# Softmax attention: turned scores on 32-row tiles in place of turned probabilities

## The chip, the cores and the metric

One Trainium2 chip, one of its cores. The metric is the device time of one execution in microseconds (us), the median of several runs.

## The reference, cut to what matters

A chain of layers on eight images of 16 x 16 pixels with 32 channels: a deformable convolution, a block of small convolutions, a linear attention, a spectral mixer, a softmax attention and a layer of experts. The change touches the softmax attention alone. After the images are taken as eight batches of 256 tokens:

```python
t = t + _L3_attn_ref(_ln_t(t), L3_attn_Wq, ...)      # _ln_t: each token less its mean, over its deviation

q = input_data @ Wq.T + bq                           # D = 32, and k, v alike
energy = jnp.einsum('btd,bsd->bts', q, k) / scale    # scale = sqrt(32)
attn = jax.nn.softmax(energy, axis=-1)
return jnp.einsum('bts,bsd->btd', attn, v)
```

## The kernel before, in words

The work is one program written out by hand for five engines: TensorE, VectorE, ScalarE, GpSimd, and SyncE for transfers. Each engine takes its own list in order, and semaphores tie the lists together. Whatever stands behind a waiting instruction on its engine waits too.

The eight batches are numbered b = 2 bq + b2, with bq in 0 to 3 and b2 in 0 or 1. In the channel layout the partitions are (bq, 32 channels) and the columns (b2, 256 tokens), so that a 32-partition strip holds the channels of two batches.
The softmax attention before the change, by the lines of the profile:

- VectorE sums the mixer's result into tT (L767) and normalises the tokens (L723 to L739), with a square root on ScalarE (L978) between. Meanwhile TensorE runs 22 small keep-alive matmuls on constant data (L1038). Four transposes bring the tokens to channels (L1327), and ScalarE copies them to nA (L982).
- TensorE projects queries (L1334), keys (L1335) and values (L1337). ScalarE copies the queries in four strips into q_sel, where each of the four slots holds one strip and zeros elsewhere (L1002), so that a matmul over all 128 partitions sees one batch. VectorE copies keys (L772) and values (L774).
- For each batch, scores3 (L1349) makes the scores with queries on partitions; VectorE takes the row maximum (L788) and scales and negates it (L789). ScalarE takes the exponentials, two of 256 columns, each with its row sum accumulated (L1016).
- turn3 (L1360) transposes the four 128 x 128 blocks of probabilities; ScalarE copies the even batches to SBUF (L1009), VectorE the odd ones (L784). values3 (L1370) multiplies them with the values. TensorE's order is written out: turn3(b), scores3(b + 3), values3(b - 1).
- VectorE divides by the sums (L795, L799), adds to tT (L802) and normalises for the experts.

The fills on GpSimd touched by the change stand far ahead, behind the deformable convolution (from L440): hid_pad, a column of ones, q_sel (L443), then u_hi and u_lo (L445). At that time VectorE and TensorE work through the block of small convolutions in a chain; its relu is L647. In other places the prediction compares with L1130 and L1180, matmuls whose outputs of 32 partitions lie on four column tiles.

Of the kernel before, what the change touches and what calls it, by code (L numbers as in the profile page):

```python
# [69 lines left out]
def conv_attn_hybrid(nc, x_in, early_in, deform_in, select_in, cblock_in, mix_in, spec_in, m_plus_in, m_minus_in,  # L70
                     xproj_dram, taps_dram, out):
    ctx = ExitStack()
    with ctx:
# [157 lines left out]
        def quadrant(x, q):  # L231
# [11 lines left out]
        val3 = sb("val3", [P, NB * BQ, C])  # L243
        mx3 = sb("mx3", [P, B, TH])
        nm3 = sb("nm3", [P, B, TH])
        pr3 = sb("pr3", [P, B, TH, T])
        den3 = sb("den3", [P, NB * BQ])
        rden3 = sb("rden3", [P, NB * BQ])
        prT = sb("prT", [P, 2, TH * TH * P])
# [71 lines left out]
        s3_ps, nm3_ready, pr3_ready, prT_ps, prT_even, prT_odd, pv3_ps = (  # L321
            sem("s3_ps"), sem("nm3_ready"), sem("pr3_ready"), sem("prT_ps"), sem("prT_even"), sem("prT_odd"), sem("pv3_ps"))
# [84 lines left out]
        def _(pool):  # L407
# [35 lines left out]
            nc.gpsimd.memset(q_sel[:], 0.0).then_inc(q_zero, 1)  # L443
            for u in (u_hi, u_lo):
                nc.gpsimd.memset(u[:].bitcast(F32), 0.0).then_inc(shift_zero, 1)  # L445
# [5 lines left out]
        def _(dve):  # L451
# [320 lines left out]
            V.tensor_scalar(k3[:], PS[:, 3, :], m_("bk3"), None, ALU.add).then_inc(k3_ready, 1)  # L772
            dve.wait_ge(v3_ps, 1)
            V.tensor_tensor(val3[:].rearrange("t (n q) c -> t n q c", q=BQ),  # L774
                            PS[:, 0, :].rearrange("t (n q c) -> t n q c", q=BQ, c=C),
                            m_("bv3").rearrange("t (q c) -> t q c", c=C).unsqueeze(1).broadcast_to([P, NB, BQ, C]),
                            ALU.add).then_inc(val3_ready, 1)

            def copy_prT(b):
                if b % 2:  # L780
                    dve.wait_ge(prT_ps, b + 1)
                    if b >= 2:
                        dve.wait_ge(pv3_ps, b - 1)
                    V.tensor_copy(prT[:, 1, :], PS[:, 2, :]).then_inc(prT_odd, 1)  # L784

            for b in range(B):
                dve.wait_ge(s3_ps, b + 1)
                step(V.tensor_reduce(mx3[:, b, :], PS[:, 4 + b % 4, :].rearrange("t (h s) -> t h s", h=TH), AX.X, ALU.max))  # L788
                V.tensor_scalar(nm3[:, b, :], mx3[:, b, :], -float(C) ** -0.5, None, ALU.mult).then_inc(nm3_ready, 1)  # L789
                if b >= 2:  # L790
                    copy_prT(b - 2)
            copy_prT(B - 2)
            copy_prT(B - 1)
            dve.wait_ge(pr3_ready, TH * B)
            step(V.reciprocal(rden3[:], den3[:]))  # L795
            dve.wait_ge(pv3_ps, B)
            for b2 in range(B2):
                cols = slice(b2 * N // 2, (b2 + 1) * N // 2)
                last = V.tensor_tensor(by_token(att3[:, cols]), by_token(PS[:, (3, 0)[b2], 0:N // 2]),  # L799
                                       rden3[:, b2 * half:(b2 + 1) * half].unsqueeze(2).broadcast_to([P, half, C]), ALU.mult)  # L800
            step(last)
            step(V.tensor_tensor(tT[:], tT[:], att3[:], ALU.add))  # L802
# [52 lines left out]
        def _(act):  # L855
# [141 lines left out]
            token_std(1)  # L997
            copy_nA(0)
            act.wait_ge(q3_ps, 1)
            for bq in range(BQ):  # L1000
                ch = slice(bq * C, (bq + 1) * C)
                A.activation(q_sel[ch, bq, :], PS[ch, 2, :], ACT.Identity, bias=m_("bq3")[ch, :]).then_inc(q3_ready, 1)  # L1002

            def copy_prT(b):
                if b % 2 == 0:
                    act.wait_ge(prT_ps, b + 1)
                    if b >= 2:
                        act.wait_ge(pv3_ps, b - 1)
                    A.activation(prT[:, 0, :], PS[:, 1, :], ACT.Copy).then_inc(prT_even, 1)  # L1009

            for b in range(B):
                act.wait_ge(nm3_ready, b + 1)
                bq, b2 = divmod(b, B2)
                for h in range(TH):
                    n = (b2 * TH + h) * BQ + bq
                    A.activation(pr3[:, b, h, :], PS[:, 4 + b % 4, h * T:(h + 1) * T], ACT.Exp, bias=nm3[:, b, h:h + 1],  # L1016
                                 scale=float(C) ** -0.5, accum_out=den3[:, n:n + 1]).then_inc(pr3_ready, 1)
                if b >= 2:
                    copy_prT(b - 2)
            copy_prT(B - 2)  # L1020
            copy_prT(B - 1)
# [11 lines left out]
        def _(pe):  # L1033
# [289 lines left out]
            def to_channels(v):  # L1323
                keep_clock(22)
                pe.wait_ge(tok_normed, NB + v + 1)
                for n in range(NB):
                    last = M.transpose(PS[:, 1, n * P:(n + 1) * P], tok_n[:, n * P:(n + 1) * P], e_("ident"))  # L1327
                last.then_inc(nA_ps, 1)
                keep_clock(3)
                pe.wait_ge(nA_ready, v + 1)  # L1330
# [5 lines left out]
            for n in range(NB):  # L1336
                last = M.matmul(PS[:, 0, n * P:(n + 1) * P], nA[:, n * P:(n + 1) * P], m_("v3"), start=True, stop=True)  # L1337
            last.then_inc(v3_ps, 1)
            keep_clock(1)
            pe.wait_ge(k3_ready, 1)  # L1340

            def scores3(b):
                bq, b2 = divmod(b, B2)
                o = b2 * T
                pe.wait_ge(q3_ready, bq + 1)
                if b >= 4:
                    pe.wait_ge(pr3_ready, TH * (b - 3))
                for h in range(TH):
                    last = M.matmul(PS[:, 4 + b % 4, h * T:(h + 1) * T], q_sel[:, bq, o + h * P:o + (h + 1) * P], k3[:, o:o + T],  # L1349
                                    start=True, stop=True)  # L1350
                last.then_inc(s3_ps, 1)

            def turn3(b):
                pe.wait_ge(pr3_ready, TH * (b + 1))
                if b >= 2:
# [235 lines left out]
```

## Time and profile before

| what | us |
|---|---|
| median of 3 runs | 403.61 |
| the three runs | 404.0, 402.99, 403.61 |
| span of the profiled execution | 403.0 |
| TensorE (matmuls) busy | 369.6 |
| VectorE, ScalarE, GpSimd busy | 261.4, 191.7, 91.9 |

The span goes from the first to the last instruction of one execution. No time of its own is listed for that execution beside the span. Busy time of pipelined matmuls includes their tails, so a full row says that TensorE always had something in flight. "PE" is TensorE, "PEld" its weight loads, "DVE" VectorE, "ACT" ScalarE, "POOL" GpSimd. In the busy time by stretch the engines stand in the order PE, PEld, DVE, ACT, POOL, and the number after them is the mean granted TensorE clock, where 1.00 is 2.4 GHz and 0.50 is 1.2 GHz.

### The profile page before, as it was taken

How to read it: one execution, taken by the hardware profiler on the slowest of the kernel's cores; microseconds unless marked ns; L12 is line 12 of the kernel's file. 1: busy time of each engine (PE TensorE's matmuls, PEld its weight loads, DVE VectorE, ACT ScalarE, POOL GpSimd, SP SyncE). 2: the span in 40 equal slices, each digit the busy share in tenths (PEclk: the TensorE clock that was granted, in tenths of full speed). 3: DMA queues.
4: the chain of work that ended last, by engine and by line, in shares of the span. 5: the costliest groups of instructions: out<-in, count | busy, mean ns of one | idle time of the engine just before them, and what ended most of it. 6: DMA issues, size and time to landing. Idle time of an engine off the chain costs nothing.

```text
span 403.0 us, 5914 instructions
## 1 busy us (share of the span) xinstructions
PE 369.6 (92%) x2212; PEld 264.1 (66%) x2212; DVE 261.4 (65%) x451; ACT 191.7 (48%) x357; POOL 91.9 (23%) x70
## 2 busy tenths in 40 slices
PE   8992799799999999999999997989399999999996
PEld 8561456356455555656565556768399999979886
DVE  4358389888999856666666624345926981545676
ACT  2372766658576675867767510017000621167220
POOL 5046245563224222231313206000700000000000
PEclk9996689999999999999999999999756999899999
DMA  7222100002330000010000108900000000000000
GB/s 276 79 26 69 35 1 2 0 2 87 97 116 18 0 28 26 2 46 2 26 28 9 39 0 211 124 11 2 0 0 2 0 2 2 0 2 0 2 0 28
DMA packets 24396, 14.08 MB, mean 35 GB/s; under 512 B 20720, under 2 KB 21872, under 8 KB 24112
## 3 DMA queue, kind: packets, MB, share of 16 engines
q1 hardware_dynamic: 24368, 13.70, 13.5%
q8 instruction: 18, 0.29, 0.3%
q14 instruction: 10, 0.08, 0.1%
HBM read 11.20 MB, written 2.49 MB: 34 GB/s over the span
## 4 chain that ended last, share of the span: by engine, by line
PE 66%; DVE 21%; ACT 7%; issue 3%; SPq 2%; DMA 1%; DVEq 0%; POOL 0%; ACTq 0%; POOLq 0%
PE PS L1117 8%; PE PS L1130 7%; PE PS L1308 7%; PE PS L1121 6%; PE PS L1118 6%; PE PS L1038 6%; PE PS L1107 5%; DVE prod L569 4%; PE PS L1186 3%; DVE q_sel L689 2%; PE PS L1263 2%; PE PS L1172 2%; DVE mhat L564 2%; PE PS L1370 2%; PE PS L1095 1%
## 5 line engine op out<-in xcount | busy, mean ns | idle before, releaser
L569 DVE TENSOR_TENSOR prod<-PS,hat_x 128x512 f32<-128x512 f32 (+1 forms) x160 | 96.0, 632 | 15.6 <-PE PS L1121 15.1
L422 POOL TENSOR_TENSOR mhat_lo<-mhat,mhat_hi 128x512 fp32r<-128x512 f32 (+1 forms) x40 | 49.0, 1226 | 122.1 <-ACT mhat_hi L923 102.8
L1117 PE MATMUL PS<-mhat_hi,img_hi 128*128 128x512 f32 (+1 forms) x160 | 71.0, 444 | 1.5 <-DVE prod L569 1.1
L1121 PE MATMUL PS<-mhat_lo,img_hi 128*128 128x512 f32 (+1 forms) x160 | 60.8, 380 | 0.0
L1118 PE MATMUL PS<-mhat_hi,img_lo 128*128 128x512 f32 (+1 forms) x160 | 60.7, 379 | 0.0
L1117 PEld LDWEIGHTS PS<-mhat_hi,img_hi 128*128 128x128 f32 x160 | 30.6, 191 | 41.4 <-DVE prod L569 24.5
L1038 PE MATMUL PS<-idle 128*128 128x128 f32 x360 | 51.4, 303 | 1.0 <-POOL idle L408 1.0
L1038 PEld LDWEIGHTS PS<-idle 128*128 128x128 f32 x360 | 49.2, 217 | 3.4 <-issue 2.2
L564 DVE TENSOR_TENSOR mhat<-hat_y,PS 128x512 f32<-128x512 f32 (+1 forms) x40 | 25.3, 632 | 35.1 <-ACT hat_y L905 35.1
L1130 PE MATMUL PS<-prod,deform 128*32 128x512 f32 (+1 forms) x320 | 39.2, 562 | 1.7 <-ACT x_tok L929 1.1
L901 ACT ACTIVATE abs_y<-PS 128x512 f32<-128x512 f32 (+1 forms) x40 | 22.2, 554 | 31.6 <-PE PS L1107 31.6
L1107 PE MATMUL PS<-rows,select 73*128 73x512 bf16 (+1 forms) x120 | 31.7, 374 | 3.8 <-ACT rows L893 1.6
L1121 PEld LDWEIGHTS PS<-mhat_lo,img_hi 128*128 128x128 f32 x160 | 30.6, 191 | 6.1 <-POOL mhat_lo L422 0.4
L1118 PEld LDWEIGHTS PS<-mhat_hi,img_lo 128*128 128x128 f32 x160 | 31.0, 194 | 4.6 <-issue 1.9
L923 ACT ACTIVATE mhat_hi<-mhat 128x512 fp32r<-128x512 f32 (+1 forms) x40 | 23.6, 589 | 17.0 <-DVE mhat L564 17.0
L905 ACT ACTIVATE hat_y<-abs_y 128x512 f32<-128x512 f32 (+1 forms) x40 | 23.5, 589 | 1.3
L893 ACT ACTIVATE rows<-PS 73x1024 bf16<-73x1024 bf16 (+1 forms) x24 | 18.9, 792 | 10.7 <-PE PS L1095 10.7
L916 ACT ACTIVATE hat_x<-abs_x 128x512 f32<-128x512 f32 (+1 forms) x40 | 22.9, 572 | 0.0
L911 ACT ACTIVATE abs_x<-PS 128x512 f32<-128x512 f32 (+1 forms) x40 | 21.5, 538 | 0.0
L1107 PEld LDWEIGHTS PS<-rows,select 73*128 73x128 bf16 x120 | 8.8, 101 | 17.9 <-issue 8.4
L978 ACT ACTIVATE tok_v<-tok_v 128x16 f32<-128x16 f32 x3 | 0.6, 216 | 39.7 <-DVE tok_v L727 39.7
L1095 PE MATMUL PS<-select,parts 128*73 128x128 bf16 x144 | 12.7, 230 | 6.3 <-DVE parts L557 6.3
(275 smaller groups left out, 552.4 us busy)
## 6 DMA issues: line engine op xcount, KB each, us to landing
img<-m_plus_dram SPq DMA_DIRECT2D x16, 128.0 KB, 2.8
img<-m_minus_dram SPq DMA_DIRECT2D x16, 128.0 KB, 2.8
taps<-taps_dram SPq DMA_DIRECT2D x16, 120.0 KB, 4.4
cblock<-cblock_dram SPq DMA_DIRECT2D x1, 1585.5 KB, 10.0
mix<-mix_dram SPq DMA_DIRECT2D x1, 1462.0 KB, 7.1
taps_dram<-img SPq DMA_DIRECT2D x4, 256.0 KB, 2.1
taps_dram<-img SPq DMA_DIRECT2D x4, 224.0 KB, 2.3
deform<-deform_dram SPq DMA_DIRECT2D x1, 788.5 KB, 6.4
```

The source lines that it names most:

```text
L422: nc.gpsimd.tensor_tensor(mhat_lo[:, q % NBUF, 0:w], mhat[:, q % 2, 0:w], mhat_hi[:, q % NBUF, 0:w].bitcast(F32), ALU.subtract).then_inc(m ...
L564: V.tensor_tensor(mhat[:, q % 2, 0:w], hat_y[:, 0:w], PS[:, REP_M, 0:w], ALU.mult).then_inc(mhat_ready, 1)
L569: V.tensor_tensor(prod[:, q % 2, c, 0:w], PS[:, S1 + (GC * q + c) % NS1, 0:w], hat_x[:, q % NBUF, 0:w], ALU.mult).then_inc(prod_ready, 1)
L905: A.activation(hat_y[:, 0:w], abs_y[:, 0:w], ACT.Relu, bias=1.0, scale=-1.0).then_inc(hat_y_ready, 1)
L923: A.activation(mhat_hi[:, q % NBUF, 0:w], mhat[:, q % 2, 0:w], ACT.Copy).then_inc(mhat_hi_ready, 1)
L1038: M.matmul(PS[:, bank, 0:P], idle[:], idle[:], start=True, stop=True)
L1107: last = M.matmul(PS[:, bank, 0:w], s_(name)[0:ROWS, :], rows[:, b % 2, o:o + w], start=True, stop=True)
L1117: M.matmul(o, img_hi[:, b, c, :], mhat_hi[:, q % NBUF, 0:w], start=True, stop=False)
L1118: M.matmul(o, img_lo[:, b, c, :], mhat_hi[:, q % NBUF, 0:w], start=False, stop=False)
L1121: M.matmul(o, img_hi[:, b, c, :], mhat_lo[:, q % NBUF, 0:w], start=False, stop=True).then_inc(s1_ready, 1)
L1130: last = M.matmul(PS[c * C:(c + 1) * C, ACC, 0:w], d_("pick_g"), prod[:, q % 2, c, 0:w], start=(k == 0), stop=(k == NCH - 1))
L1308: last = M.matmul(PS[:, BLOCK_BANK[x], 0:B * (t1 - s0)], w, u[:, :, at:at + t1 - s0], start=(u is u_hi and i == 0), stop=(u is u_lo and i ...
```

## The change

The scores are computed twice: with queries on partitions, from which only the maximum is taken, and with keys on partitions, whose exponentials go to the value matmul as they are. Batches go in pairs (2g, 2g + 1) of the new order ORDER3, which share b2 and lie on two neighbouring strips of 32 partitions; their matmuls name those 32 partitions alone, one after the other. The maxima of a pair, kept in column bq x 32 of a zeroed tile mx3, are turned by a matmul against the identity, copied by ScalarE to one row per batch, and subtracted in PSUM by a matmul of that row with a row of -1. The exponentials are then one instruction of 512 columns per batch, without a row sum; a column of ones beside the values (val3 now has 33 columns) gives the denominator. q3 takes the buffer q_exp and is copied in two halves, the keys too. ScalarE loads the exponential table by a small dummy activation behind the square root. GpSimd gets three fills ahead of those of u_hi and u_lo. TensorE's order per round g becomes turn_max(g), values3(g - 1), less_max(g), scores3(g + 2), turned3(g + 1). The division and the sum into tT go by halves. One keep-alive matmul ahead of the scores is dropped, and the 22 behind the attention write another bank.

```diff
+q3 = q_exp
+val3 = sb("val3", [P, NB * BQ, C + 1])
+mx3 = sb("mx3", [P, B2, TH, P])
+mx3_rows = sb("mx3_rows", [P, B2, T])
+minus = sb("minus", [P, P])
+ORDER3 = [(b2, bq) for b2 in range(B2) for bq in range(BQ)]
+PAIRS3 = len(ORDER3) // 2
...
+nc.gpsimd.memset(mx3[:], 0.0).then_inc(mx3_zero, 1)
+nc.gpsimd.memset(minus[:], -1.0).then_inc(ones3_set, 1)
+nc.gpsimd.memset(val3[:, :, C:C + 1], 1.0).then_inc(ones3_set, 1)
...
 dve.wait_ge(k3_ps, 1)
-V.tensor_scalar(k3[:], PS[:, 3, :], m_("bk3"), None, ALU.add).then_inc(k3_ready, 1)
+for b2 in range(B2):
+    cols = slice(b2 * T, (b2 + 1) * T)
+    V.tensor_scalar(k3[:, cols], PS[:, 3, cols], m_("bk3"), None, ALU.add).then_inc(k3_ready, 1)
+def row_max(i):
+    b2, bq = ORDER3[i]
+    if i == 0:
+        dve.wait_ge(mx3_zero, 1)
+    dve.wait_ge(s3_ps, i + 1)
+    V.tensor_reduce(mx3[:, b2, :, bq * C], PS[:, i % 4, :].rearrange("t (h s) -> t h s", h=TH), AX.X,
+                    ALU.max).then_inc(mx3_ready, 1)
+row_max(0)
+row_max(1)
 dve.wait_ge(v3_ps, 1)
-V.tensor_tensor(val3[:].rearrange("t (n q) c -> t n q c", q=BQ),
-                PS[:, 0, :].rearrange("t (n q c) -> t n q c", q=BQ, c=C),
+V.tensor_tensor(val3[:, :, 0:C].rearrange("t (n q) c -> t n q c", q=BQ),
+                PS[:, 6, :].rearrange("t (n q c) -> t n q c", q=BQ, c=C),
                 m_("bv3").rearrange("t (q c) -> t q c", c=C).unsqueeze(1).broadcast_to([P, NB, BQ, C]),
                 ALU.add).then_inc(val3_ready, 1)
...
-for b in range(B):
-    dve.wait_ge(s3_ps, b + 1)
-    step(V.tensor_reduce(mx3[:, b, :], PS[:, 4 + b % 4, :].rearrange("t (h s) -> t h s", h=TH), AX.X, ALU.max))
-    V.tensor_scalar(nm3[:, b, :], mx3[:, b, :], -float(C) ** -0.5, None, ALU.mult).then_inc(nm3_ready, 1)
-    if b >= 2:
-        copy_prT(b - 2)
...
 for b2 in range(B2):
+    dve.wait_ge(pv3_ps, b2 + 1)
     cols = slice(b2 * N // 2, (b2 + 1) * N // 2)
-    last = V.tensor_tensor(by_token(att3[:, cols]), by_token(PS[:, (3, 0)[b2], 0:N // 2]),
-                           rden3[:, b2 * half:(b2 + 1) * half].unsqueeze(2).broadcast_to([P, half, C]), ALU.mult)
-step(last)
-step(V.tensor_tensor(tT[:], tT[:], att3[:], ALU.add))
+    num = PS[:, 6 + b2, 0:half * (C + 1)].rearrange("t (n c) -> t n c", c=C + 1)
+    part = rden3[:, b2 * half:(b2 + 1) * half]
+    step(V.reciprocal(part, num[:, :, C]))
+    step(V.tensor_tensor(by_token(att3[:, cols]), num[:, :, 0:C],
+                         part.unsqueeze(2).broadcast_to([P, half, C]), ALU.mult))
+    step(V.tensor_tensor(tT[:, cols], tT[:, cols], att3[:, cols], ALU.add))
 
...
 token_std(1)
+A.activation(unread[:], bn_std[:], ACT.Exp)
 copy_nA(0)
 act.wait_ge(q3_ps, 1)
-for bq in range(BQ):
-    ch = slice(bq * C, (bq + 1) * C)
-    A.activation(q_sel[ch, bq, :], PS[ch, 2, :], ACT.Identity, bias=m_("bq3")[ch, :]).then_inc(q3_ready, 1)
...
-for b in range(B):
-    act.wait_ge(nm3_ready, b + 1)
-    bq, b2 = divmod(b, B2)
-    for h in range(TH):
-        n = (b2 * TH + h) * BQ + bq
-        A.activation(pr3[:, b, h, :], PS[:, 4 + b % 4, h * T:(h + 1) * T], ACT.Exp, bias=nm3[:, b, h:h + 1],
-                     scale=float(C) ** -0.5, accum_out=den3[:, n:n + 1]).then_inc(pr3_ready, 1)
-    if b >= 2:
-        copy_prT(b - 2)
...
+for b2 in range(B2):
+    cols = slice(b2 * T, (b2 + 1) * T)
+    A.activation(q3[:, cols], PS[:, 2, cols], ACT.Identity, bias=m_("bq3")).then_inc(q3_ready, 1)
+for g in range(PAIRS3):
+    b2, bq = ORDER3[2 * g]
+    pair = slice(bq * C, (bq + 2) * C)
+    act.wait_ge(mx3_ps, g + 1)
+    A.activation(mx3_rows[pair, b2, :], PS[pair, 2 * (g % 2), 0:T], ACT.Copy).then_inc(mx3_rows_ready, 1)
+    for j in range(2):
+        act.wait_ge(sT3_ps, 2 * g + j + 1)
+        A.activation(pr3[:, 2 * g + j].rearrange("s h t -> s (h t)"), PS[:, 4 + j, :], ACT.Exp,
+                     scale=float(C) ** -0.5).then_inc(pr3_ready, 1)
...
 def to_channels(v):
-    keep_clock(22)
+    keep_clock(22, 4 if v else 7)
     pe.wait_ge(tok_normed, NB + v + 1)
     for n in range(NB):
         last = M.transpose(PS[:, 1, n * P:(n + 1) * P], tok_n[:, n * P:(n + 1) * P], e_("ident"))
...
 M.matmul(PS[:, 2, :], m_("q3"), nA[:], start=True, stop=True).then_inc(q3_ps, 1)
 M.matmul(PS[:, 3, :], m_("k3"), nA[:], start=True, stop=True).then_inc(k3_ps, 1)
 for n in range(NB):
-    last = M.matmul(PS[:, 0, n * P:(n + 1) * P], nA[:, n * P:(n + 1) * P], m_("v3"), start=True, stop=True)
+    last = M.matmul(PS[:, 6, n * P:(n + 1) * P], nA[:, n * P:(n + 1) * P], m_("v3"), start=True, stop=True)
 last.then_inc(v3_ps, 1)
-keep_clock(1)
-pe.wait_ge(k3_ready, 1)
-def scores3(b):
-    bq, b2 = divmod(b, B2)
+def members(g):
+    return [(2 * g + j, j, *ORDER3[2 * g + j]) for j in range(2)]
+def scores3(g):
+    b2 = ORDER3[2 * g][0]
+    pe.wait_ge(q3_ready, 1 if g == 0 else B2)
+    pe.wait_ge(k3_ready, 1 if g == 0 else B2)
+    if g >= 2:
+        pe.wait_ge(mx3_rows_ready, g - 1)
     o = b2 * T
-    pe.wait_ge(q3_ready, bq + 1)
-    if b >= 4:
-        pe.wait_ge(pr3_ready, TH * (b - 3))
     for h in range(TH):
-        last = M.matmul(PS[:, 4 + b % 4, h * T:(h + 1) * T], q_sel[:, bq, o + h * P:o + (h + 1) * P], k3[:, o:o + T],
+        for i, j, _, bq in members(g):
+            ch = slice(bq * C, (bq + 1) * C)
+            last = M.matmul(PS[:, i % 4, h * T:(h + 1) * T], q3[ch, o + h * P:o + (h + 1) * P], k3[ch, o:o + T],
+                            start=True, stop=True)
+            if h == TH - 1:
+                last.then_inc(s3_ps, 1)
+def turned3(g):
+    for i, j, b2, bq in members(g):
+        if g >= 1:
+            pe.wait_ge(pr3_ready, i - 1)
+    for h in range(TH):
+        for i, j, b2, bq in members(g):
+            ch, o = slice(bq * C, (bq + 1) * C), b2 * T
+            M.matmul(PS[:, 4 + j, h * T:(h + 1) * T], k3[ch, o + h * P:o + (h + 1) * P], q3[ch, o:o + T],
+                     start=(h == 0), stop=False)
+def turn_max(g):
+    _, _, b2, bq = members(g)[0]
+    pair = slice(bq * C, (bq + 2) * C)
+    pe.wait_ge(mx3_ready, 2 * g + 2)
+    for h in range(TH):
+        last = M.matmul(PS[pair, 2 * (g % 2), h * P:(h + 1) * P], mx3[:, b2, h, pair], e_("ident"),
                         start=True, stop=True)
-    last.then_inc(s3_ps, 1)
-def turn3(b):
-    pe.wait_ge(pr3_ready, TH * (b + 1))
-    if b >= 2:
-        pe.wait_ge((prT_even, prT_odd)[b % 2], b // 2)
-    for s in range(TH):
+    last.then_inc(mx3_ps, 1)
+def less_max(g):
+    pe.wait_ge(mx3_rows_ready, g + 1)
+    for i, j, b2, bq in members(g):
+        row = slice(bq * C, bq * C + 1)
         for h in range(TH):
-            o = (s * TH + h) * P
-            last = M.transpose(PS[:, 1 + b % 2, o:o + P], pr3[:, b, h, s * P:(s + 1) * P], e_("ident"))
-    last.then_inc(prT_ps, 1)
-def values3(b):
-    bq, b2 = divmod(b, B2)
-    pe.wait_ge((prT_even, prT_odd)[b % 2], b // 2 + 1)
-    for h in range(TH):
-        n = h * BQ + bq
-        for s in range(TH):
-            o = (s * TH + h) * P
-            last = M.matmul(PS[:, (3, 0)[b2], n * C:(n + 1) * C], prT[:, b % 2, o:o + P],
-                            val3[:, (b2 * TH + s) * BQ + bq, :], start=(s == 0), stop=(s == TH - 1))
-    last.then_inc(pv3_ps, 1)
-for b in range(3):
-    scores3(b)
-pe.wait_ge(val3_ready, 1)
-for b in range(B):
-    turn3(b)
-    if b + 3 < B:
-        scores3(b + 3)
-    if b >= 1:
-        values3(b - 1)
-values3(B - 1)
+            last = M.matmul(PS[:, 4 + j, h * T:(h + 1) * T], minus[row, :], mx3_rows[row, b2, :],
+                            start=False, stop=(h == TH - 1))
+        last.then_inc(sT3_ps, 1)
+def values3(g):
+    for i, j, b2, bq in members(g):
+        pe.wait_ge(pr3_ready, i + 1)
+        for h in range(TH):
+            n = h * BQ + bq
+            for s in range(TH):
+                last = M.matmul(PS[:, 6 + b2, n * (C + 1):(n + 1) * (C + 1)], pr3[:, i, s, h * P:(h + 1) * P],
+                                val3[:, (b2 * TH + s) * BQ + bq, :], start=(s == 0), stop=(s == TH - 1))
+    if g % (PAIRS3 // B2) == PAIRS3 // B2 - 1:
+        last.then_inc(pv3_ps, 1)
+scores3(0)
+turned3(0)
+scores3(1)
+pe.wait_ge(ones3_set, 2)
+for g in range(PAIRS3):
+    turn_max(g)
+    if g == 1:
+        pe.wait_ge(val3_ready, 1)
+    if g >= 1:
+        values3(g - 1)
+    less_max(g)
+    if g + 2 < PAIRS3:
+        scores3(g + 2)
+    if g + 1 < PAIRS3:
+        turned3(g + 1)
+values3(PAIRS3 - 1)
 
```

## Rows read from the trace of the kernel before

**Rows 1.** Busy time by stretch: span, then each engine's busy us (instructions), clock granted
```profile
290.70:304.90 14.20, 14.20 (x59) 13.48 (x59) 4.37 (x8) 0.00 (x0) 0.00 (x0) 0.50 0.00 0
344.30:347.60 3.30, 3.30 (x31) 3.30 (x31) 0.81 (x2) 0.74 (x2) 0.00 (x0) 1.00 0.00 0
347.60:351.20 3.60, 3.60 (x19) 3.60 (x19) 3.21 (x5) 0.00 (x0) 0.00 (x0) 0.53 0.00 0
...
361.90:376.90 15.00, 14.96 (x117) 14.34 (x118) 7.22 (x17) 10.18 (x33) 0.00 (x0) 1.00 0.00 0
```

**Rows 2.** The chain that ended last, 355 to 379 (start, us)
```profile
359.48 1.28 ACT L1016
...
375.03 1.88 PE PS L1370 x16
377.00 0.77 DVE att L799 x2
377.79 0.70 DVE tT L802
```

**Rows 3.** The timeline of TensorE in the softmax attention (start, us recorded)
```profile
357.33 1.05 PE L1337 MATMUL PS<-mix,nA 128*128 128x128 f32 x8
...
358.44 2.75 PE L1349 MATMUL PS<-k,q_sel 128*128 128x256 f32 x12
...
365.38 0.63 PE L1360 MATMUL PS<-early,pr 128*128 128x128 f32 x4
...
365.86 1.03 PE L1349 MATMUL PS<-k,q_sel 128*128 128x256 f32 x4
...
366.72 0.97 PE L1370 MATMUL PS<-val,prT 128*128 128x32 f32 x8
...
367.53 0.63 PE L1360 MATMUL PS<-early,pr 128*128 128x128 f32 x4
```

**Rows 4.** The timeline of TensorE where matmuls lie on column tiles
```profile
154.85 1.07 PE L1130 MATMUL PS<-prod,deform 128*32 128x512 f32 x8
155.85 0.50 PE L1117 MATMUL PS<-mhat_hi,img_hi 128*128 128x512 f32 x1
...
238.22 0.38 PE L1180 MATMUL PS<-xproj,deform 128*32 128x256 f32 x1
238.23 0.40 PE L1180 MATMUL PS<-mxy,deform 128*32 128x256 f32 x1
```

**Rows 5.** Groups by line, 353 to 378.6: busy us, mean ns of one | idle before
```profile
L1016 ACT ACTIVATE pr<-PS,nm 128x256 f32<-128x256 f32 x16 | 7.4, 473 | 3.0 <-DVE nm L789 3.0
...
L788 DVE TENSOR_REDUCE mx<-PS 128x2 f32<-128x512 f32 x8 | 5.5, 690 | 4.3 <-PE PS L1349 4.3
...
L1009 ACT ACTIVATE prT<-PS 128x512 f32<-128x512 f32 x4 | 2.4, 602 | 0.6 <-PE PS L1360 0.6
...
L795 DVE RECIPROCAL rden<-den 128x16 f32<-128x16 f32 x1 | 0.2, 241 | 0.0
```

**Rows 6.** The timeline of GpSimd and VectorE after the first block
```profile
242.34 1.81 POOL L443 MEMSET q_sel<- 128x2048 f32 x1
...
244.09 2.02 POOL L445 MEMSET u_hi<- 128x2304 f32 x1
244.24 2.02 DVE L647 TENSOR_SCALAR relu<-lin 128x256 f32<-128x256 f32 x1
246.05 2.16 POOL L445 MEMSET u_lo<- 128x2304 f32 x1
...
248.16 0.29 DVE L647 TENSOR_SCALAR relu<-lin 128x256 f32<-128x256 f32 x1
```

**Rows 7.** The timeline behind the mixer: keep-alive matmuls and normalised tokens
```profile
347.63 6.75 PE L1038 MATMUL PS<-idle 128*128 128x128 f32 x44
...
352.21 0.69 DVE L739 TENSOR_TENSOR tok_n<-tok_c,tok_r 128x512 f32<-128x512 f32 x1
```

More of the change, by code:

```diff
@@ L242, in conv_attn_hybrid @@
         k3 = sb("k3", [P, N])
-        val3 = sb("val3", [P, NB * BQ, C])
-        mx3 = sb("mx3", [P, B, TH])
-        nm3 = sb("nm3", [P, B, TH])
+        q3 = q_exp
[3 more added lines that the diff above has]
+        minus = sb("minus", [P, P])
         pr3 = sb("pr3", [P, B, TH, T])
-        den3 = sb("den3", [P, NB * BQ])
         rden3 = sb("rden3", [P, NB * BQ])
-        prT = sb("prT", [P, 2, TH * TH * P])
+        ORDER3 = [(b2, bq) for b2 in range(B2) for bq in range(BQ)]
+        PAIRS3 = len(ORDER3) // 2
         att3 = sb("att3", [P, N])
@@ L320, in conv_attn_hybrid @@
             sem("k3_ready"), sem("val3_ready"))
-        s3_ps, nm3_ready, pr3_ready, prT_ps, prT_even, prT_odd, pv3_ps = (
-            sem("s3_ps"), sem("nm3_ready"), sem("pr3_ready"), sem("prT_ps"), sem("prT_even"), sem("prT_odd"), sem("pv3_ps"))
+        s3_ps, mx3_zero, mx3_ready, mx3_ps, mx3_rows_ready, sT3_ps, pr3_ready, pv3_ps, ones3_set = (
+            sem("s3_ps"), sem("mx3_zero"), sem("mx3_ready"), sem("mx3_ps"), sem("mx3_rows_ready"), sem("sT3_ps"),
+            sem("pr3_ready"), sem("pv3_ps"), sem("ones3_set"))
         router_ps, gate_logit, gate_exp, expert_ps, expert_read, moe_ps, moe_ready = (
@@ L777, in _ @@
                             ALU.add).then_inc(val3_ready, 1)
-            def copy_prT(b):
-                if b % 2:
-                    dve.wait_ge(prT_ps, b + 1)
-                    if b >= 2:
-                        dve.wait_ge(pv3_ps, b - 1)
-                    V.tensor_copy(prT[:, 1, :], PS[:, 2, :]).then_inc(prT_odd, 1)
-            for b in range(B):
-                dve.wait_ge(s3_ps, b + 1)
-                step(V.tensor_reduce(mx3[:, b, :], PS[:, 4 + b % 4, :].rearrange("t (h s) -> t h s", h=TH), AX.X, ALU.max))
-                V.tensor_scalar(nm3[:, b, :], mx3[:, b, :], -float(C) ** -0.5, None, ALU.mult).then_inc(nm3_ready, 1)
-                if b >= 2:
-                    copy_prT(b - 2)
@@ L792, in _ @@
[L792 to L796, printed above, removed]
+            for i in range(2, len(ORDER3)):
+                row_max(i)
             for b2 in range(B2):
+                dve.wait_ge(pv3_ps, b2 + 1)
                 cols = slice(b2 * N // 2, (b2 + 1) * N // 2)
-                last = V.tensor_tensor(by_token(att3[:, cols]), by_token(PS[:, (3, 0)[b2], 0:N // 2]),
-                                       rden3[:, b2 * half:(b2 + 1) * half].unsqueeze(2).broadcast_to([P, half, C]), ALU.mult)
@@ L997, in _ @@
             token_std(1)
+            A.activation(unread[:], bn_std[:], ACT.Exp)
             copy_nA(0)
             act.wait_ge(q3_ps, 1)
-            for bq in range(BQ):
-                ch = slice(bq * C, (bq + 1) * C)
-                A.activation(q_sel[ch, bq, :], PS[ch, 2, :], ACT.Identity, bias=m_("bq3")[ch, :]).then_inc(q3_ready, 1)
-            def copy_prT(b):
-                if b % 2 == 0:
-                    act.wait_ge(prT_ps, b + 1)
-                    if b >= 2:
-                        act.wait_ge(pv3_ps, b - 1)
-                    A.activation(prT[:, 0, :], PS[:, 1, :], ACT.Copy).then_inc(prT_even, 1)
-            for b in range(B):
-                act.wait_ge(nm3_ready, b + 1)
-                bq, b2 = divmod(b, B2)
-                for h in range(TH):
-                    n = (b2 * TH + h) * BQ + bq
-                    A.activation(pr3[:, b, h, :], PS[:, 4 + b % 4, h * T:(h + 1) * T], ACT.Exp, bias=nm3[:, b, h:h + 1],
-                                 scale=float(C) ** -0.5, accum_out=den3[:, n:n + 1]).then_inc(pr3_ready, 1)
-                if b >= 2:
-                    copy_prT(b - 2)
-            copy_prT(B - 2)
-            copy_prT(B - 1)
+            for b2 in range(B2):
[10 more added lines that the diff above has]
+                                 scale=float(C) ** -0.5).then_inc(pr3_ready, 1)
             token_std(2)
@@ L1351, in scores3 @@
-                last.then_inc(s3_ps, 1)
-            def turn3(b):
-                pe.wait_ge(pr3_ready, TH * (b + 1))
-                if b >= 2:
-                    pe.wait_ge((prT_even, prT_odd)[b % 2], b // 2)
-                for s in range(TH):
-                    for h in range(TH):
-                        o = (s * TH + h) * P
-                        last = M.transpose(PS[:, 1 + b % 2, o:o + P], pr3[:, b, h, s * P:(s + 1) * P], e_("ident"))
-                last.then_inc(prT_ps, 1)
```

## The prediction, made before the result was known

> **What bounds the kernel now.** I began with the windows over the second half. The softmax attention, from its first score matmul at 358.44 to the sum into tT at 378.49, takes 20.0 us, and from 361.9 to 376.9 TensorE is busy 14.96 of 15.00 us at a granted clock of 1.00, the 2.4 GHz level, while ScalarE works 10.2 and VectorE 7.2 [rows 1]. So TensorE bounds the stage, and the reader should ask of every new instruction what it adds there. The chain of waits agrees: it leaves TensorE only for ScalarE's table load at the start (1.28) and for VectorE at the end, the two divisions (0.77) and the sum (0.70) [rows 2]. The timeline then gives the price list. One turn of the old loop (one batch) is 365.38 to 367.53, 2.15 us: four transposes 0.48, the scores 0.86 (two matmuls of 256 columns, two records each, so 0.215 a record), the values 0.81 (eight records, 0.10 each, the spacing of the 128-column transposes, though only 32 columns stream). A result is there some 0.17 after the next group may start (recorded 1.03 against a spacing of 0.86) [rows 3].
>
> **What goes.** The 32 transposes (8 x 0.48 = 3.8 us of TensorE), the eight copies of the turned probabilities, the eight small negations, the 16 accumulator reads, the four query copies (two half-length ones take their place), one keep-alive matmul ahead of the scores. Only the transposes lie on the bound. The table load moves to the earlier normalisation, where ScalarE waits for the next transposes anyway; it was on the path only for the first probabilities [rows 2].
>
> **What comes, per pair of batches.** Scores, now two 32-row tiles side by side; the turned scores, the same again; two small matmuls that turn the maximum; four one-row matmuls of 256 columns that subtract it; the values unchanged (16 records, 1.62). What does a tile of 32 rows cost? The trace has no row tile. Its nearest rows are column tiles: eight records of 512 columns on four tiles take 1.00 us from start to next start, where one after the other they would take 8 x 0.43 = 3.4, and two tiles fed in runs of four records start 0.01 apart [rows 4]. So a pair's group of eight 256-column records costs 0.86 if two tiles run together, 1.72 if they do not; I take 0.86, since the column tiles come within 0.14 of perfect. Less than 0.86 is excluded by the columns of one tile. Those 0.14 are also my only price for changing between tiled and whole-array work: 0 to 0.15 a change, and I take 0.15 (0.10 before the values). Turning the maximum is four records of 128 columns, 0.43 by the transposes. The Trainium skill, TensorE: Matmul & The Clock Gate, section "Measured speedup vs the span model", reports 3.07x for four row tiles at 512 columns rather than four. Taken as 1.30 times the time for two tiles as well (an estimate from that page), eight groups on the path would add 8 x 0.26 = 2.1 us, and the sum below would give 409.1; no run here shows it yet.
>
> **The new order, step by step.** The value projections still end at 357.33 + 0.86 = 358.19 [rows 3]; one change, and the scores start at 358.34, as now. The key and query copies, now halved (0.47 by the 256-column exponentials, [rows 5]), are ready by then. Scores of pair 0, turned scores, scores of pair 1: 3 x 0.86, change 0.15, 361.07. The first two maxima (0.17 + 2 x 0.69 after the scores, [rows 5]) are there at 360.75, so TensorE is the later one. Turning 0.43, latency 0.17, ScalarE's copy of 64 rows 0.47 by the same row, then the subtraction 0.86: 363.0. From here a round repeats three times. The two exponentials of 512 columns follow the subtraction: 0.17 + 2 x 0.60 = 1.37 (between 0.47 and twice that; nearest is the 512-column copy from PSUM at 0.602 [rows 5]). Ahead of them in TensorE's queue stand only the next scores, 0.86, so TensorE waits 0.51 (in the last round, which has no scores, 1.37); queued behind that wait is everything else. Then turned scores 0.86, change 0.15, turning 0.43, change 0.10, values 1.62 (they hide the row copy), change 0.15, subtraction 0.86. A round is 5.54 us for two batches, against 4.30 now; three end at 379.6. Last comes one exponential (0.77), its values and those of its partner, 1.62: 382.0, seen by VectorE at 382.1. The first half of the division and sum is hidden; the second is the reciprocal 0.24, division 0.38, half a sum some 0.40, gaps 0.1: 383.2, against 378.49. The stage **loses 4.7 us**.
>
> The three new fills on GpSimd stand ahead of the fills of u_hi and u_lo, and this is far away in time but on the path. Today a VectorE relu that begins at 244.24, 0.29 elsewhere, lasts 2.02, because the fill of u_hi holds it from 244.09; it ends 0.15 after that fill, before u_lo's fill is through [rows 6]. With the change the fill it meets is that of mx3, a quarter of q_sel's 1.81, so 0.45: the relu ends near 244.7, 1.56 earlier. The next relu then comes at 246.6 and meets u_hi's fill, which now ends near 247.0: 0.27 back. The convolutions behind it are a chain of VectorE and TensorE, so **1.3 us** are gained and carried on. Bounds: 1.7 at most (2.02 less 0.29), and a loss of up to 0.7 if a relu waits out two fills. The queues of ScalarE and SP gain no entry ahead of a wait there; the maximum's fill is needed 115 us later. The early query, key and table moves cost nothing: cover is the value projections, 0.86.
>
> **Sum:** +4.7 - 1.3 = +3.4. The profiled execution spans 403.0 us; the runs shown are 402.99 to 404.0, median 403.61, so next to nothing lies around the span. I put the difference on the median: **407.0**. With changes of tiling free (1.5 less) and exponentials at 0.47 (0.8 less) this case reaches down to 404.7; with a relu that gains nothing (1.3) and groups at the 1.00 for 0.86 of the column tiles (8 x 0.14) up to 409.4.
>
> **Rivals.** (a) *The row tiles do not run together.* For it: no row tile is in the trace. Against: the column tiles. Scores at 1.72 then cover the exponentials, and a round becomes 7.6, 7.6 and 6.7: +5.3; the start loses 2.4 and 0.9, the end gains 0.6. Sum +8, 415.
>
> (b) *The clock falls to the 1.2 GHz level inside the stage.* For it: from 344.3 to 347.6 TensorE was busy without a gap at 1.00, with 32-column matmuls alone, and right behind them the clock was 0.53; and from 290.7 to 304.9 it stayed at 0.50 with TensorE busy throughout in another attention of scores and 33-column values [rows 1]. The new round holds 1.6 us of such values, waits of 0.5 to 1.4, and work that fills only part of the array. Against: the old loop, also with values, held 1.00. The Trainium skill, on the same page in the section "A second HAM failure mode: psum-queue depth-cycling", describes how short idle spells between matmul groups cost the clock, which would make this rival the likely one; the old loop has hardly any, so the trace neither agrees nor differs. Price: at the lower level a round is some 4.1 longer. A fall in the last round gives 3.9 and 1.6 for the last values, 412.5; before the first, 421; in the middle 417.
>
> (c) *Not slower: the waits vanish.* TensorE's own records in the new stage are 4 x (0.86 + 0.86 + 0.43 + 0.86 + 1.62) = 18.5, as long as the old stage from 358.44 to 376.91 [rows 2, 3]. If waits and changes cost nothing, the stage is even, the shorter end gives 0.4 and GpSimd 1.3: 401.9. It would need tiles of one pair working beneath groups of the other, as the runs of L1180 overlap [rows 4], and exponentials that end under the scores. My sum has 5.1 us of waits and changes; below 2.9 the kernel is not slower, below 0.5 it is faster. Against it: turned scores wait for both exponentials by the program. The keep-alive matmuls behind the mixer could help: the clock dips under them, and they end at 354.38, 1.48 after the normalised tokens [rows 1, 7]; without the dip up to 1.3 more.
>
> (d) *The relu does not slip between the short fills.* Then the gain is gone: 408.3, inside the first case.
>
> **How the numbers follow.** A measurement here can tell about 0.3%, 1.2 us. The forecast gets 0.53, (d) with it; (a) 0.12; (b) 0.23; (c) 0.12, half of it faster by over 0.3%, half within. So faster 0.06, same 0.06, slower 0.88. The range runs from 404.5, which leaves (c) out, to 418, which takes in (a) and most of (b).
>
> **What would show it.** Right: score and turned-score records of two tiles starting together, a round near 5.5 us, TensorE idle about 0.5 before the turned scores and 1.4 before the last, the relu of 244.24 near 0.5 us long, granted clock 1.00 from 358 to 384. Wrong: records of the two tiles one behind the other (a), 0.5 in the stage's clock (b), rounds below 4.6 with no gap ahead of the turned scores (c), the relu still near 2 (d).

## The result, and the profile after

The changed kernel takes **424.18 us** (median of 4 runs, 422.55 to 425.17) against 403.81 for the kernel before, now the median of four runs: 1.0504 times the time before, 95% interval 1.0467 to 1.0541. The prediction was 407.0, in a range of 404.5 to 418. The sign was right; the size was not, and the time lies above the range. Single executions far above the others of their kernel, one of 585.2 us with the three fills alone and one of 412.3 us in the run with 64 rows, are left out of the ratios below.

The busy time by stretch tells most of it (span; then busy us and instructions of PE, PEld, DVE, ACT and POOL; granted clock). This is the changed kernel, its attention from the query copies to the last values:

```profile
353.90:361.60 7.70, 6.41 (x54) 4.59 (x53) 4.20 (x8) 2.30 (x5) 0.00 (x0) 0.99 0.01 2
361.70:394.40 32.70, 30.75 (x132) 24.83 (x133) 3.29 (x7) 5.67 (x10) 0.00 (x0) 0.50 0.00 1
```

Where the old loop held 1.00 [rows 1], the new one loses the clock at about 361.4, early in the first of its three rounds, in the 0.39 us for which TensorE waits for the exponentials ahead of the turned scores. It then has 0.50 to the end. The timeline of the same kernel (start, us recorded), TensorE in the attention and behind it:

```profile
355.57 1.13 PE L1349 MATMUL PS<-k,q_exp 32*128 32x256 f32 x8
...
356.54 0.38 PE L1361 MATMUL PS<-q_exp,k 32*128 32x256 f32 x2
...
356.55 0.48 PE L1349 MATMUL PS<-k,q_exp 32*128 32x256 f32 x2
...
358.24 0.62 PE L1369 MATMUL PS<-early,mx 128*64 128x128 f32 x4 [0.56 <-DVE mx L787]
359.33 1.14 PE L1378 MATMUL PS<-mx_rows,minus 1*128 1x256 f32 x8 [0.47 <-ACT mx_rows L1013]
...
361.72 2.07 PE L1361 MATMUL PS<-q_exp,k 32*128 32x256 f32 x8 [0.39 <-ACT pr L1016]
...
364.77 3.62 PE L1388 MATMUL PS<-val,pr 128*128 128x33 f32 x16
...
368.32 2.08 PE L1378 MATMUL PS<-mx_rows,minus 1*128 1x256 f32 x8
...
378.27 2.08 PE L1378 MATMUL PS<-mx_rows,minus 1*128 1x256 f32 x8
...
388.22 2.08 PE L1378 MATMUL PS<-mx_rows,minus 1*128 1x256 f32 x8
...
394.41 7.33 PE L1034 MATMUL PS<-idle 128*128 128x128 f32 x44
...
399.50 0.69 DVE L745 TENSOR_TENSOR tok_n<-tok_c,tok_r 128x512 f32<-128x512 f32 x1
```

What to see: the row tiles do run side by side. Eight score records take 0.97 to the next start (355.57 to 356.54), not 1.72, and the turned scores of one pair start 0.01 ahead of the scores of the next, on the other two tiles. These two groups, 16 records, are through in about the 0.97 of one. The subtraction starts at 359.33, 3.76 behind the first scores. But from there the rounds, read from one subtraction (L1378) to the next, are 8.99, 9.95 and 9.95 us, and the values of a pair alone take 3.6 where they took 2 x 0.81 [rows 3]. Behind the attention the 44 keep-alive records also run slowly, and TensorE reaches the normalised tokens, ready at 400.19, only at 401.57.

On GpSimd and VectorE in the convolution block, answering to [rows 6]:

```profile
244.57 0.52 POOL L447 MEMSET mx<- 128x512 f32 x1
244.72 0.52 DVE L653 TENSOR_SCALAR relu<-lin 128x256 f32<-128x256 f32 x1
...
245.38 2.01 POOL L451 MEMSET u_hi<- 128x2304 f32 x1
...
247.15 0.39 DVE L653 TENSOR_SCALAR relu<-lin 128x256 f32<-128x256 f32 x1
```

The relu that lasted 2.02 now lasts 0.52, held by the short fill alone, and the next one 0.39. From yA to the end of the block 25.8 us pass in place of 27.2.

The two profiled spans, 403.0 and 421.7, differ by 18.7. Along the path: the attention from first scores to the sum into tT goes from 20.05 to 40.26 (+20.2); the convolution block gives 1.4; from its end to the sum behind the mixer 0.6; the keep-alive behind the mixer 1.3, because the clock held 1.00 there in this execution and TensorE took the tokens 0.06 after they were ready; the value projections 0.1; the keep-alive behind the attention costs 1.3; and the deformable convolution ended 0.5 later in this execution. 20.2 - 1.4 - 0.6 - 1.3 - 0.1 + 1.3 + 0.5 = 18.6, and the rest is rounding. The medians differ by 20.4, more than these two spans: the profiled execution of the changed kernel, 423.44, lies 0.7 below its median, and that of the kernel before some 1.0 above (an estimate: its span of 403.0 and the 1.8 by which other executions of it exceed their spans).

### The profile page after: what moved, and what is told of

Read it like the earlier page. It is cut to its first block, busy times and chain, and to the rows that moved or that the text cites. A ratio compares the mean times of both kernels' runs of the same rounds, so it can differ in the third digit from the quotient of the medians.

```text
span 421.7 us, 5967 instructions
## 1 busy us (share of the span) xinstructions
PE 387.4 (92%) x2258; PEld 275.7 (65%) x2258; DVE 256.6 (61%) x442; ACT 185.7 (44%) x332; POOL 92.8 (22%) x73
## 4 chain that ended last, share of the span: by engine, by line
PE 64%; DVE 24%; ACT 6%; issue 3%; SPq 2%; DMA 1%; POOL 0%; DVEq 0%; ACTq 0%; POOLq 0%
PE PS L1113 8%; PE PS L1126 7%; PE PS L1114 6%; PE PS L1117 6%; PE PS L1103 5%; PE PS L1304 5%; DVE prod L575 4%; PE PS L1034 4%; PE PS L1388 3%; PE PS L1182 3%; DVE u_lo L761 2%; DVE q_sel L695 2%; PE PS L1259 2%; PE PS L1378 2%; PE PS L1168 2%
## 5 line engine op out<-in xcount | busy, mean ns | idle before, releaser
L1034 PE MATMUL PS<-idle 128*128 128x128 f32 x358 | 50.5, 301 | 1.0 <-POOL idle L411 1.0
```

Of the source, the lines that this page charges most:

```text
L1034: M.matmul(PS[:, bank, 0:P], idle[:], idle[:], start=True, stop=True)
```

## The experiments

**Only the scores on 32 rows, in the kernel before.** The same records in the same order, and only fewer rows named: does the part-filled array alone cost the clock?

```diff
-M.matmul(PS[:, 4 + b % 4, ...], q_sel[:, bq, o + h * P:o + (h + 1) * P], k3[:, o:o + T], ...)
+M.matmul(PS[:, 4 + b % 4, ...], q_sel[bq * C:(bq + 1) * C, bq, o + h * P:o + (h + 1) * P],
+         k3[bq * C:(bq + 1) * C, o:o + T], ...)
```

> The kernel before, with one edit: its score matmuls name the 32 rows of their batch and not all 128 (the others were zeros). Spacing and waits stay as they were. If a part-filled array makes the clock fall, the attention shows 0.50 and the time is 410 to 418. If it does not, the clock stays at 1.00 and the time is that of before, 403 to 405, the tiling changes adding up to 8 x 2 x 0.15 = 2.4.

Measured 419.13 us, 1.0388 (1.0342 to 1.0434). Busy time by stretch of this kernel, then two groups of its timeline:

```profile
358.80:361.40 2.60, 2.05 (x13) 1.52 (x12) 1.98 (x4) 2.54 (x5) 0.00 (x0) 1.00 0.00 0
361.60:394.00 32.40, 31.85 (x119) 26.02 (x120) 8.50 (x20) 10.90 (x35) 0.00 (x0) 0.50 0.00 1
```

```profile
358.75 2.10 PE L1349 MATMUL PS<-k,q_sel 32*128 32x256 f32 x12
362.15 1.09 PE L1361 MATMUL PS<-early,pr 128*128 128x128 f32 x4 [1.31 <-ACT pr L1016]
```

The clock falls at about 361.6, in the wait for the first probabilities, and stays at half while TensorE is busy 31.85 of 32.40 us. Naming fewer rows is enough to lose it. One thing changed besides, though: the first three batches of scores take 2.10 recorded in place of 2.75 [rows 3], as the third lies on another strip and overlaps with the one ahead, and so the wait is 1.31 where the old kernel had 0.75 (to 361.94). This run alone does not say whether the fall needs the longer wait; the runs below, with the waits covered, bear on that.

**The same on 64 rows** (`bq // 2 * 64:bq // 2 * 64 + 64` in both operands).

> The kernel before with its score matmuls over the 64 rows that hold their batch (32 rows gave 419 and a clock of 0.50 from 361 on). If half the rows are enough, the clock holds and the time is 403 to 405. If not, it falls somewhere in the attention: 408 to 419.

406.22 us, 1.004 (1.0002 to 1.0078), with single runs from 403.8 to 412.3. The profiled one held the clock:

```profile
358.00:379.20 21.20, 20.65 (x139) 17.05 (x138) 11.05 (x24) 13.53 (x40) 0.00 (x0) 1.00 0.01 2
```

So half the rows can hold the clock. One turn of its loop in the timeline:

```profile
365.65 0.63 PE L1361 MATMUL PS<-early,pr 128*128 128x128 f32 x4
366.21 1.13 PE L1349 MATMUL PS<-k,q_sel 64*128 64x256 f32 x4
367.27 1.08 PE L1371 MATMUL PS<-val,prT 128*128 128x32 f32 x8
368.19 0.64 PE L1361 MATMUL PS<-early,pr 128*128 128x128 f32 x4
```

At the full clock it takes 2.54 us where the old one took 2.15 [rows 3]: two changes between 64 and 128 rows cost 0.39, 0.2 each, which makes up the 1.8 us by which the stage is longer. That price was not in the 403 to 405 expected. The longest single run, 412.3, has the lowest mean granted clock of the eight, 0.933 against 0.949 in the profiled one; whether half the rows sometimes lose the clock in the attention is not shown.

**Keep-alive matmuls in the waits of the changed kernel.**

```diff
+def fill(n):
+    for _ in range(n):
+        M.matmul(PS[:, 7, 384:512], idle[:], idle[:], start=True, stop=True)
...
+fill(3)
 for g in range(PAIRS3):
     turn_max(g)
+    if g == 0:
+        fill(3)
...
     if g + 2 < PAIRS3:
         scores3(g + 2)
+    fill((3, 3, 7, 4)[g])
```

> The changed kernel with keep-alive matmuls (128 x 128, full array, into unused columns of bank 7) in TensorE's waits of the attention: 3 ahead of the first turned maximum, 3 ahead of the first subtraction, then 3, 3, 7 and 4 behind the scores. If the waits made the clock fall, it stays at 1.00 from 356 to 380, a round is some 5.5 to 5.8 us in place of 9.9, and the time is 406 to 409. If the half-filled array or the 33-column values made it fall, the clock still falls to 0.50 and the time is 424 or a little more.

421.37 us, 1.044 (1.0402 to 1.0478). The clock fell, as the second theory has it, but later, and the time lies below its 424:

```profile
356.00:368.40 12.40, 12.40 (x106) 10.20 (x106) 4.55 (x8) 2.29 (x5) 0.00 (x0) 1.00 0.00 1
368.40:382.20 13.80, 13.80 (x62) 11.00 (x58) 2.35 (x5) 2.10 (x5) 0.00 (x0) 0.52 0.00 1
```

Without a gap on TensorE the clock lasts until some 12.4 us behind the first scores in place of 5.9, then falls all the same, in the second round, after 12.40 busy of 12.40 us. So the fall does not need a wait. Why it came later is open: the keep-alive matmuls cover the waits and also add work on the full array, and this run does not separate the two. The one round that ran before the fall was 6.35 us.

**More of them:** 6, 6, 10 and 4 behind the scores, and 6 between the values and the subtraction.

> The first experiment with more keep-alive: 6 behind the scores of a round (10 where there are none), and 6 between the values and the subtraction. If enough full-array work holds the clock, it stays at 1.00 through the attention, a round is 7.6 to 7.9 us of which 2.1 are fill beyond the waits, and the time is 410 to 414; the structure alone at the full clock is then 5.5 to 5.9 a round. If it still falls in the first rounds, 420 to 430.

417.70 us, 1.0361 (1.0325 to 1.0398), less than the changed kernel although TensorE has 100 records more. First its attention by stretch, then one round of it in the timeline:

```profile
358.00:391.60 33.60, 33.60 (x278) 28.77 (x278) 6.81 (x13) 7.13 (x13) 0.00 (x0) 1.00 0.01 1
```

```profile
362.35 1.14 PE L1382 MATMUL PS<-mx_rows,minus 1*128 1x256 f32 x8
363.31 1.04 PE L1353 MATMUL PS<-k,q_exp 32*128 32x256 f32 x8
364.28 1.60 PE L1338 MATMUL PS<-idle 128*128 128x128 f32 x12
365.81 1.13 PE L1365 MATMUL PS<-q_exp,k 32*128 32x256 f32 x8
366.88 0.65 PE L1373 MATMUL PS<-early,mx 128*64 128x128 f32 x4
367.46 1.97 PE L1392 MATMUL PS<-val,pr 128*128 128x33 f32 x16
369.27 1.58 PE L1338 MATMUL PS<-idle 128*128 128x128 f32 x12
370.78 1.14 PE L1382 MATMUL PS<-mx_rows,minus 1*128 1x256 f32 x8
```

Now the clock holds through the attention, and the round of 8.43 can be taken apart: 1.53 and 1.51 are fill, of which the exponentials would have taken 0.4 as a wait anyway, so the structure alone is 5.8 us a round. Without the fill beyond the waits (2.7 in each of the three rounds, some 0.9 ahead of and behind them) 417.7 becomes 409. That is an estimate from these rows and was not run; no version of the change without fill held the clock. The total was above the 410 to 414 expected: the fills beyond the waits are some 9 and not 6.3, and in the profiled execution the keep-alive behind the mixer ran through a dip of the clock (tokens ready at 351.46, transposed from 353.90).

**Scores and turned scores over all 128 rows** in the changed kernel, one batch after the other; the queries go in four strips into q_sel, as in the kernel before.

```diff
-... q3[ch, o + h * P:o + (h + 1) * P], k3[ch, o:o + T], ...
+... q_sel[:, bq, o + h * P:o + (h + 1) * P], k3[:, o:o + T], ...
...
-... k3[ch, o + h * P:o + (h + 1) * P], q3[ch, o:o + T], ...
+... k3[:, o + h * P:o + (h + 1) * P], q_sel[:, bq, o:o + T], ...
```

> The changed kernel, but its scores and turned scores contract over all 128 rows (one operand is the query buffer with zeros in the other batches' strips, as in the kernel before), so two batches no longer run side by side and TensorE has some 14 more records' time of 0.215 a pair, 0.97 turned into 1.72 twice. If the part-filled array is what lets the clock fall, the clock now stays at 1.00, a round is 7.0 in place of 9.9 us, and the time is 411 to 415, less than 424 with more work. If the waits or the 33-column values let it fall, it falls again, a round is 12 or more, and the time is 430 to 438.

419.13 us, 1.0394 (1.0362 to 1.0427): nearly twice the time on these matmuls at equal clock (1.74 a pair for 0.97), and less than 424.18.

```profile
361.30:377.80 16.50, 15.55 (x96) 12.56 (x96) 3.64 (x7) 3.83 (x8) 0.00 (x0) 1.00 0.00 0
377.80:394.00 16.20, 15.22 (x72) 13.27 (x73) 3.81 (x7) 2.92 (x5) 0.00 (x0) 0.62 0.00 1
```

```profile
378.12 3.64 PE L1361 MATMUL PS<-q_sel,k 128*128 128x256 f32 x8 [1.25 <-ACT pr L1016]
381.69 0.65 PE L1369 MATMUL PS<-early,mx 128*64 128x128 f32 x4
```

The clock holds for two rounds (7.21 us each) and falls in the third, which has no scores to cover the exponentials: TensorE stands still for 1.25 us behind the values and the one-row subtraction. So both theories had a part. The turned scores that follow run at half clock (3.64) on all rows, and from 381.7 to 384 the granted clock is 1.00 again. In the 32-row loop of the old kernel it did not come back in 32 us, which speaks against the longer wait at its start as the whole explanation of that run.

**The same with 7 and 4 keep-alive matmuls** in that wait and ahead of the last values.

> The full-array version of the changed kernel (its clock held for two rounds and fell in the third, behind a wait of 1.25 us that no scores cover), with 7 keep-alive matmuls in that wait and 4 ahead of the last values. If that wait let the clock fall, it holds 1.00 to the end of the attention, the last round is about 7.3 us in place of 8.5, the last values 1.8 in place of 3.4 and the keep-alive behind it no longer late: 413 to 415. If the wait is not the cause, 419 again.

417.58 us, 1.0357 (1.0284 to 1.043); the profiled execution is the fastest of the four, 415.75 at a span of 414.0:

```profile
361.00:384.60 23.60, 23.60 (x159) 19.66 (x155) 3.64 (x7) 5.92 (x12) 0.00 (x0) 1.00 0.01 1
384.80:391.00 6.20, 6.20 (x32) 6.20 (x32) 3.99 (x8) 0.71 (x2) 0.00 (x0) 0.51 0.00 0
```

With the wait covered the third round is run at 1.00, and the fall comes later, at about 384.7, under the last 33-column values and without a gap ahead of it. Set beside the first experiment with keep-alive matmuls, this is the nearest to a test of the rows alone: there, with 32 rows and every wait covered, the clock fell in the second round; here, with 128 rows and less fill, it held through all three. That the wait let it fall in the third round of the version before fits too, but the fill is also more work on the full array. The median came out above the 413 to 415 expected. The four runs go from 415.75 to 420.93 while their mean granted clock goes from 0.951 to 0.939, so the fall probably does not come at the same place each time.

**The subtraction over 32 rows** in place of one, 31 of them zeros (`row = slice(bq * C, (bq + 1) * C)`).

> The changed kernel, its subtraction of the maximum over 32 rows (31 of them zeros) and not over one. If the single active row makes the clock fall, the attention holds 1.00 and the time is 407 to 410. If not, the clock falls as before and the time is 422 to 425.

A single run: 419.88 us. The clock is 1.00 until 364.4 and 0.50 from 364.6 to 392, so it falls all the same, some 9.4 us behind the first scores in place of 5.9. The single active row is not needed for the fall; one run does not say whether it moves it.

**The three fills alone, in the kernel before**, ahead of those of u_hi and u_lo.

> The kernel before with three fills of 512, 128 and 16 columns a partition on GpSimd ahead of those of u_hi and u_lo (into buffers that are written over later). If the forecast for GpSimd is right, the relu of the convolution block is 0.5 us long in place of 2.0, and the time is 402.4, 1.3 to 1.5 below before; if the clock's dip under the keep-alive matmuls behind the mixer also moves, up to 1.3 less still, 401. If the gain is given back later, 403.8.

403.48 us against 403.74, 0.9993 (0.9967 to 1.0018): no difference. The timeline and, below it, the busy time by stretch of this kernel:

```profile
243.25 0.53 POOL L444 MEMSET nA<- 128x512 f32 x1
243.40 0.52 DVE L650 TENSOR_SCALAR relu<-lin 128x256 f32<-128x256 f32 x1
...
345.41 7.95 PE L1041 MATMUL PS<-idle 128*128 128x128 f32 x44
...
350.00 0.69 DVE L742 TENSOR_TENSOR tok_n<-tok_c,tok_r 128x512 f32<-128x512 f32 x1
353.20 0.60 PE L1330 MATMUL PS<-early,tok_n 128*128 128x128 f32 x4
```

```profile
345.00:351.00 6.00, 6.00 (x29) 6.00 (x30) 4.56 (x8) 0.22 (x1) 0.00 (x0) 0.50 0.00 0
```

The relu is as short as forecast and the block 1.4 us shorter (25.78 from yA to its end, 27.15 before). In the profiled execution the gain is given back 100 us later: the clock fell under the keep-alive matmuls behind the mixer, for 6 us and not 3.6, and they ended 2.5 us after the tokens, where before it was 1.3 [rows 7].

**A version a little faster than both.** The kernel before with the parts of the change that leave its matmuls alone: the three fills, the early table load, the batches in the order of b2, and division and sum by halves.

```diff
+nc.gpsimd.memset(nA[:], 0.0)                  # and two short ones, ahead of u_hi and u_lo
...
 token_std(1)
+A.activation(unread[:], bn_std[:], ACT.Exp)
...
-bq, b2 = divmod(b, B2)
+b2, bq = divmod(b, BQ)                        # scores3, values3 and the exponentials
...
 for b2 in range(B2):
+    dve.wait_ge(pv3_ps, BQ * (b2 + 1))
     cols = slice(b2 * N // 2, (b2 + 1) * N // 2)
...
+    step(V.tensor_tensor(tT[:, cols], tT[:, cols], att3[:, cols], ALU.add))
```

> The kernel before with those parts of the change that do not touch its matmuls: the three fills ahead of u_hi and u_lo, the early load of the exponential table, batches in the order of b2, and the division and the sum into tT by halves. The first exponential should start some 0.35 earlier, the end of the attention should be 0.7 shorter, the relu 1.4 earlier; the clock stays at 1.00. 401.3 to 402.7, unless the keep-alive matmuls behind the mixer take the 1.4 back, 402.7 to 403.

401.48 us, 0.9951 (0.993 to 0.9972): 0.5% faster, a small gain but clear of the interval. And with 16 keep-alive matmuls behind the mixer in place of 22:

> The same with 16 in place of 22 keep-alive matmuls behind the mixer. In the run with the three fills alone these ended 2.5 us after the normalised tokens were there, because the clock dipped under them for 6 us. With 16 they end 1.2 to 1.3 earlier where it dips, which gives 400.5 to 402; where the shorter stretch lets the clock stay low into the attention, 404 to 412.

401.15 us, 0.9938 (0.9918 to 0.9959). The stretch from the mixer to the end of the attention:

```profile
345.60:374.00 28.40, 26.49 (x193) 23.87 (x193) 17.07 (x35) 16.33 (x45) 0.00 (x0) 1.00 0.01 1
```

The clock holds, and the attention is 19.1 us in place of 20.05: the first transposes come 0.34 earlier behind the scores and the end is 0.6 shorter, as expected. The two versions do not differ by more than their intervals.

## Why the prediction was wrong

The step that failed is the clock of the stage: the sum took the round at a granted clock of 1.00, as 5.54 us, and the runs showed 0.50 there and rounds of 8.99 to 9.95. The prediction gave 0.53 to a stage at 1.00 and 0.23 to its rival (b), a fall of the clock, on the ground that the old loop, "also with values, held 1.00". It had named "work that fills only part of the array" as a point for the fall, but did not weigh it. The old scores contracted over 128 rows, zeros among them, and so used every row of the array. With 32 rows in that same loop the clock was lost; with 128 rows in the changed kernel it held for two rounds, and for three with the late wait covered. So the rows are a cause that the runs show. How far the values of 33 columns, the one-row matmuls and the waits add to it is not shown.

Rival (b) was priced at 421 for a fall before the first round, and the clock fell early in that round; measured were 424.2. Its rounds were right, 3 x 9.6 against 28.9. It was short by some 1.5 behind them: from the start of the last subtraction to the end of the sum into tT pass 7.6 us where the price holds 6.1, as the last subtraction was not taken at the low clock. It also left out the keep-alive matmuls behind the attention (+1.3). The range was cut at 418, below that end of its own rival.

The other steps, one by one:

- *Row tiles side by side.* Held for two tiles: 0.97 a group of eight records where 0.86 was taken and 1.72 feared. The estimate from the Trainium skill, TensorE: Matmul & The Clock Gate, section "Measured speedup vs the span model", was 1.12; the trace lies between. What the forecast did not have is that the turned scores and the next pair's scores run on four tiles at once: its 3 x 0.86 ahead of the first turned maximum were two groups' time. TensorE did not gain by it, as it then waited 0.56 for the maxima, which the forecast had ready in time. So the first subtraction, 3.76 behind the first scores where 3.80 was forecast, came out right by two errors that cancel.
- *A round at the full clock.* 5.54 was taken; the round taken apart above gives 5.8. The changes of tiling, taken at 0.10 to 0.15, are 0.2 each by the 64-row run, where they lie in the spacing of the groups (1.06 for scores of 0.86). The waits ahead of the turned scores were 0.39, and 1.25 in the last round, where 0.51 and 1.37 were taken.
- *The structure loses, the clock apart.* It does: 5.8 a round against 4.30 [rows 3], and 409 for the whole, an estimate that was not run, at the upper end of the forecast's own case. The old loop's 3.8 us of transposes were bought with second scores, turned maxima, subtractions and waits that a longer chain puts on TensorE.
- *The relu and the fills.* Size and cause held, 1.4. What became of the gain did not: alone it was given back in the profiled execution, because the keep-alive behind the mixer is a fixed amount of work and takes longer when the clock dips. In the changed kernel the clock happened not to dip there.
- *The dummy exponential, halved copies, shorter end.* At no cost, as taken; from the first keep-alive record behind the last values to the end of the sum into tT pass 1.42 us, 394.41 to 395.83, where it was 1.76 before (376.73 to 378.49).
- *Nothing lies around the span.* Off: the changed kernel's four runs are 1.7 to 1.9 us above their spans. It cancels in the difference between the two kernels.
- *A fall from short waits.* The Trainium skill, on the same page in the section "A second HAM failure mode: psum-queue depth-cycling", lays such falls to short idle spells between matmul groups. Here the clock of the kernel with covered waits fell after 12.40 busy of 12.40 us, so the measurement decides against waits as the only cause. A part is left to them: in three versions (the changed kernel, the old loop with 32 rows, the third round on 128 rows) the fall came in or right behind a wait, of 0.39, 1.31 and 1.25 us.

What stays open: where in the attention the clock falls from run to run, and how the one-row and 33-column matmuls and the waits share in it with the 32-row matmuls. All four row tiles ran together only for the 1 us from 356.54 on; no run kept four of them filled through the loop.

## What to carry to other kernels

Ahead of cutting a matmul to the rows that it needs, ask what that does to the clock: the zeros that the old scores multiplied made a batch no slower than with 64 rows (0.86 against 1.06), and with them the loop kept 2.4 GHz. A busy TensorE and covered waits are not enough evidence that the clock will hold, so compare, group by group, how many rows and columns are at work with a stage of the same trace that lost it. And a gain far ahead of a fixed block of keep-alive work counts only if that block is not what is waited for: with the three fills alone 1.4 us were gained and none of it was clear of the noise at the end.

## What the runs showed of the hardware

- With 128, 64 and 32 rows in the scores of one and the same loop the time was 403.8, 406.2 and 419.1 us, and the clock in the profiled attention 1.00, 1.00 and, from 361.6 on, 0.50.
- After a fall the granted clock was back at 1.00 behind one group of 128-row turned scores (378.12 to 381.69 in the version on all rows); in the 32 us of the old loop with 32-row scores it did not come back.
- Matmuls on four row tiles of 32 run side by side: two groups of eight records, on two tiles each, started in turn from 356.54 on and took some 0.97 together, as one such group alone does.
- More work can be less time: 100 keep-alive records in the attention brought 424.2 down to 417.7, and score matmuls of nearly twice the length brought it to 419.1.
- A VectorE relu that meets a GpSimd fill waits for that one fill and then goes ahead of the next: 2.02 behind 2304 columns, 0.52 behind 512, in each kernel that had them.
